# A state sum by accumulated transpositions in a Mamba and mixture-of-experts layer

**Profiler page.** How to read it: one execution, slowest core, us unless ns; L and a number is a source line. 1 busy time by engine, 2 the same in 40 slices (tenths; PEclk the granted TensorE clock), 3 DMA queues, 4 the chain that set the end, 5 groups by cost and what they waited for, 6 DMA issues and landing times.

```text
span 590.3 us, 4982 instructions
## 1 busy us (share of the span) xinstructions
PE 520.0 (88%) x1302; PEld 223.9 (38%) x1302; DVE 478.6 (81%) x640; ACT 358.8 (61%) x559; POOL 480.6 (81%) x302
## 2 busy tenths in 40 slices
PE   7767999789988999889998999879998899976996
PEld 3322443334433344344443444333443434422442
DVE  1149898898959988698977989598986989699594
ACT  3684796648774595637856496736856377642340
POOL 2456899989997799959999699968999599955571
PEclk8786899898998899889998899999998899987999
DMA  6231133443245243433436232451344235331320
GB/s 161 76 107 55 58 107 107 136 106 96 83 120 142 54 113 107 131 84 89 113 101 158 75 97 84 119 137 62 108 103 142 54 98 121 103 111 38 93 84 18
DMA packets 46746, 58.27 MB, mean 99 GB/s; under 512 B 8702, under 2 KB 22270, under 8 KB 46718
## 3 DMA queue, kind: packets, MB, share of 16 engines
q1 hardware_dynamic: 45918, 57.94, 35.8%
q10 hardware_dynamic: 704, 0.02, 0.1%
q0 software_dynamic: 96, 0.00, 0.0%
HBM read 55.33 MB, written 2.62 MB: 98 GB/s over the span
## 4 chain that ended last, share of the span: by engine, by line
PE 44%; DVE 33%; issue 10%; ACT 10%; POOL 1%; POOLq 1%; DMA 1%; DVEq 0%
DVE h_ring L779 19%; PE y_ps L993 18%; PE job_ps L885 5%; DVE bx_dve L759 5%; PE job_ps L938 4%; DVE hid L745 4%; PE job_ps L928 3%; PE job_ps L926 3%; ACT hid L594 3%; PE job_ps L932 3%; PE job_ps L890 2%; DVE hid L750 2%; DVE yz L798 2%; ACT L594 2%; ACT L541 1%
## 5 line engine op out<-in xcount | busy, mean ns | idle before, releaser
L470 POOL TENSOR_TENSOR hc<-h_ring,c_sb 128x1024 f32<-128x1024 f32 x126 | 295.9, 2366 | 24.0 <-DVE h_ring L779 19.1
L612 ACT ACTIVATE decay_ps<-dt,a_neg 128x512 f32<-128x512 f32 x256 | 172.3, 686 | 161.8 <-DVE h_ring L779 161.2
L993 PE MATMUL y_ps<-hc,ident 128*128 128x512 f32 x512 | 247.6, 611 | 0.2 <-POOL hc L470 0.2
L460 POOL TENSOR_TENSOR bx_pool<-dtu,b_sb 128x1024 f32<-128x1024 f32 x60 | 141.7, 2362 | 18.5 <-DVE h_ring L779 17.0
L993 PEld LDWEIGHTS y_ps<-hc,ident 128*128 128x128 f32 x512 | 97.7, 194 | 117.2 <-issue 112.4
L779 DVE TENSOR_TENSOR_SCAN h_ring<-decay_ps,carry,bx_dve 128x512 f32<-128x512 f32 x104 | 127.1, 1264 | 9.1 <-ACT decay_ps L612 9.1
L779 DVE TENSOR_TENSOR_SCAN h_ring<-decay_ps,carry,bx_pool 128x512 f32<-128x512 f32 x88 | 107.4, 1261 | 4.2 <-ACT decay_ps L612 4.2
L759 DVE TENSOR_TENSOR bx_dve<-b_ps,dtu 128x1024 f32<-128x1024 f32 x68 | 81.6, 1201 | 17.1 <-PE b_ps L974 16.9
L943 PE MATMUL job_ps<-xn_t,w 128*128 128x512 f32 x80 | 47.3, 674 | 24.7 <-DVE hid L745 23.0
L745 DVE TENSOR_TENSOR hid<-job_ps,hid 128x512 f32<-128x512 f32 x40 | 27.2, 681 | 39.2 <-ACT hid L594 39.2
L926 PE MATMUL job_ps<-xn_t,w_in 128*128 128x512 f32 x64 | 43.1, 792 | 9.2 <-ACT xz L541 8.4
(11 more groups left out here) (88 smaller groups left out, 489.4 us busy)
## 6 DMA issues: line engine op xcount, KB each, us to landing
c_sb<-bc_rows SPq DMA_DIRECT2D x128, 256.0 KB, 3.5
b_sb<-bc_rows SPq DMA_DIRECT2D x60, 256.0 KB, 4.5
x_t<-in_L_attn_x_dram SPq DMA_DIRECT2D x8, 256.0 KB, 5.4
x_res<-in_L_attn_x_dram SPq DMA_DIRECT2D x8, 256.0 KB, 5.8
out_dram<-out_sb SPq DMA_DIRECT2D x8, 256.0 KB, 2.2
w<-in_L_ffn_routed_w_dram SPq DMA_DIRECT2D x3, 256.0 KB, 3.0
bc_rows<-bc_sb SPq DMA_DIRECT2D x8, 64.0 KB, 1.6
w_in<-in_L_attn_W_in_dram SPq DMA_DIRECT2D x1, 256.0 KB, 3.5
```

The source lines that it names most:

```text
L460: pool.tensor_tensor(bx_pool[:, i % BX_POOL_RING], dtu[:, c % 2], b_sb[:, i % B_RING].unsqueeze(1).to_broadcast([P, KD, CHUNK]), ALU.mult) ...
L470: pool.tensor_tensor(hc[:, g % Y_RING], h_ring[:, :, g % H_RING], c_sb[:, g % C_RING].unsqueeze(1).to_broadcast([P, KD, CHUNK]), ALU.mult) ...
L612: nc.scalar.activation(decay_ps[:, k], dt[:, c % 2, k], ACT.Exp, scale=a_neg[:, k, s:s + 1]).then_inc(s_decay, 1)
L993: ins = mm(y_ps[:, k], ident[:], hc[:, g % Y_RING, k], start=False, stop=(s == STATES - 1))
```

**Old kernel.**

| | before |
|---|---|
| median time | 588.09 us |
| the profiled execution's own time | 592.08 us |
| its span | 590.3 us |
| PE busy | 520.0 us (88%) |
| VectorE (DVE) busy | 478.6 us (81%) |
| GpSimd (POOL) busy | 480.6 us (81%) |
| ScalarE (ACT) busy | 358.8 us (61%) |
| busy in the turn from 254 to 322 us | PE 62.85, DVE 58.88, ACT 44.02, POOL 60.99 us |
| granted TensorE clock, that turn | 0.95 |
| chain that ended last | PE 44%, DVE 33%, issue 10%, ACT 10% |

**Reference program.**

```python
xn = layernorm(x)                                  # x: 2 x 2048 x 128
xz = xn @ W_in + b_in                              # 2 x 256 inner channels
x_proj, z = split(xz, 2); u = silu(x_proj)
Bm, Cm = split(u @ W_x + b_x, 2)                   # 16 states each
dt = softplus(u @ W_dt + b_dt)
def step(h, inp):                                  # scanned over 2048 tokens
    u_t, dt_t, B_t, C_t = inp
    h = h * exp(dt_t[..., None] * A) + (dt_t * u_t)[..., None] * B_t[:, None, :]
    y_t = einsum('bds,bs->bd', h, C_t) + D_param * u_t
    return h, y_t
out = x + (y * silu(z)) @ W_out + b_out
out += top-2-of-8 experts (SwiGLU, 64 wide, softmaxed gates) + 2 shared experts, on xn
```

**Change tried.** For chunks 0 to 6 the state sum in `y_ps` is kept with the tokens on the partitions: each 128x128 block of `hc` is transposed on TensorE and the transpositions accumulate in PSUM, 8 for a state. The summand D*u is made by ScalarE in SBUF (`skip`) and transposed likewise. Once a chunk, ScalarE copies `y_ps` to `yz` and TensorE turns it back with 8 transpositions into `y_ps`, on which `finish_y` now waits. Chunk 7 keeps the old form. The ring of states goes from 12 to 8, that of `hc` from 6 to 7.

```diff
@@ -32,7 +32,7 @@
 POOL_B_LAST = [1, 5, 9, 13]
 
 DVE_C_LAST = [13, 15]
-C_RING, Y_RING, B_RING, BX_DVE_RING, BX_POOL_RING, H_RING = 4, 6, 2, 3, 2, 12
+C_RING, Y_RING, B_RING, BX_DVE_RING, BX_POOL_RING, H_RING = 4, 7, 2, 3, 2, 8
 CARRY = 4
 assert H_RING % CARRY == 0 and STATES % CARRY == 0
 N_FIRST, N_SECOND, N_WEIGHTS, N_SMALL = 3, 1 + PARTS, 11, 4
@@ -50,7 +50,7 @@
 
 LOAD_B, SPREAD_B, BX, DECAY, SCAN, KEEP, LOAD_C, TIMES_C, SUM = 0, 0, -1, -3, -4, -4, -4, -5, -8
 
-STATS, RSTD, NORM, FINISH_Y, TOP2, DIFF, RATIO, TOTAL, GATES, SILU_XZ = 2, 2, 4, 7, 8, 8, 9, 10, 10, 10
+STATS, RSTD, NORM, READ_Y, TURN_Y, FINISH_Y, TOP2, DIFF, RATIO, TOTAL, GATES, SILU_XZ = 2, 2, 4, 7, 7, 7, 8, 8, 9, 10, 10, 10
 SAVE_BC, PART_1, REST_1, PART_2, REST_2, PART_3, DTU, SILU_UP = 13, 12, 13, 14, 15, 15, (14, 15), 19
 LOAD_X = 8
 
@@ -131,6 +131,11 @@
 
 C_BY_POOL = [(c, s) for c in range(CHUNKS) for s in range(STATES) if s not in dve_c(c)]
 C_POOL_N = {key: i for i, key in enumerate(C_BY_POOL)}
+
+
+def turned(c):
+
+    return c < CHUNKS - 1
 
 
 def state(c, s):
@@ -226,6 +231,7 @@
         soft = sb("soft", [P, KD, CHUNK])
         dt = sb("dt", [P, 2, KD, CHUNK])
         dtu = sb("dtu", [P, 2, KD, CHUNK])
+        skip = sb("skip", [P, KD, CHUNK])
         yz = sb("yz", [P, KD, CHUNK])
         o_t = sb("o_t", [D, CHUNK])
         out_sb = sb("out_sb", [P, NT, D])
@@ -315,6 +321,9 @@
         s_hc = sem("hc_ready")
         s_hc_dve = sem("hc_by_dve")
         s_sum = sem("summed")
+        s_skip = sem("skip_ready")
+        s_yread = sem("y_read_by_tokens")
+        s_yback = sem("y_turned_back")
         s_yz = sem("yz_ready")
 
         s_O = sem("out_proj_done")
@@ -612,6 +621,19 @@
                     nc.scalar.activation(decay_ps[:, k], dt[:, c % 2, k], ACT.Exp,
                                          scale=a_neg[:, k, s:s + 1]).then_inc(s_decay, 1)
 
+            def skip_term(c):
+                if c >= 1:
+                    act.wait_ge(s_sum, STATES * (c - 1) + 1)
+                for k in range(KD):
+                    nc.scalar.activation(skip[:, k], xz[:, c % 2, k], ACT.Copy, scale=d_par[:, k:k + 1]
+                                         ).then_inc(s_skip, 1)
+
+            def read_y(c):
+                if c >= 1:
+                    act.wait_ge(s_O, c)
+                act.wait_ge(s_sum, STATES * (c + 1))
+                nc.scalar.copy(yz[:], y_ps[:]).then_inc(s_yread, 1)
+
             def keep_carry(c, s):
                 first = s + 1 - CARRY
                 i = state(c, first) % H_RING
@@ -641,6 +663,8 @@
                     d, s = at_state(turn, slot, KEEP)
                     if real(d) and carried(d) and (s + 1) % CARRY == 0:
                         keep_carry(d, s)
+                    if slot == READ_Y and real(turn - 1) and turned(turn - 1):
+                        read_y(turn - 1)
                     if out_at("read", turn, slot) is not None:
                         out_rows(out_at("read", turn, slot))
                     if real(turn):
@@ -683,6 +707,8 @@
                             part_2(n)
                         if slot == PART_3:
                             part_3(n)
+                            if turned(n):
+                                skip_term(n)
                         if slot == PART_3 and n == 0:
                             input_projection(n, 2, ACT.Identity)
                             input_projection(n, 3, ACT.Identity)
@@ -794,7 +820,10 @@
                     dve.wait_ge(s_zsilu, 1)
                 else:
                     dve.wait_ge(s_xz, 2 * KD * (c + 1))
-                dve.wait_ge(s_sum, STATES * (c + 1))
+                if turned(c):
+                    dve.wait_ge(s_yback, c + 1)
+                else:
+                    dve.wait_ge(s_sum, STATES * (c + 1))
                 V.tensor_tensor(yz[:], y_ps[:], xz[:, c % 2, KD:], ALU.mult).then_inc(s_yz, 1)
 
             def add_residual(c):
@@ -973,13 +1002,26 @@
                     pe.wait_ge(s_bxd, i)
                 mm(b_ps[:], selector[:, s], parts[:, c % 2], start=True, stop=True).then_inc(s_Bps, 1)
 
+            def turn_tokens(src, first, last):
+
+                for t in range(NT):
+                    for k in range(KD):
+                        at = (t % 2) * INNER + k * P
+                        ins = mm(y_ps[:, t // 2, at:at + P], src[:, k, t * P:(t + 1) * P], ident[:],
+                                 start=first and t % 2 == 0 and k == 0, stop=last and t % 2 == 1 and k == KD - 1,
+                                 is_transpose=True, skip_group_check=True)
+                return ins
+
             def add_skip(c):
-                if c == 0:
-                    pe.wait_ge(s_diag, KD)
                 if c > 0:
                     pe.wait_ge(s_yz, c)
-                for k in range(KD):
-                    mm(y_ps[:, k], d_diag[:, k], xz[:, c % 2, k], start=True, stop=False)
+                if turned(c):
+                    pe.wait_ge(s_skip, KD * (c + 1))
+                    turn_tokens(skip, True, False)
+                else:
+                    pe.wait_ge(s_diag, KD)
+                    for k in range(KD):
+                        mm(y_ps[:, k], d_diag[:, k], xz[:, c % 2, k], start=True, stop=False)
 
             def sum_states(c, s):
                 g = state(c, s)
@@ -989,9 +1031,20 @@
                     pe.wait_ge(s_hc_dve, dve_c(c).index(s) + 1)
                 else:
                     pe.wait_ge(s_hc, C_POOL_N[c, s] + 1)
+                if turned(c):
+                    ins = turn_tokens(hc[:, g % Y_RING], False, s == STATES - 1)
+                else:
+                    for k in range(KD):
+                        ins = mm(y_ps[:, k], ident[:], hc[:, g % Y_RING, k], start=False, stop=(s == STATES - 1))
+                ins.then_inc(s_sum, 1)
+
+            def turn_back(c):
+                pe.wait_ge(s_yread, c + 1)
+                y_t = yz[:].rearrange("p k (h i) -> p (k h) i", h=2)
                 for k in range(KD):
-                    ins = mm(y_ps[:, k], ident[:], hc[:, g % Y_RING, k], start=False, stop=(s == STATES - 1))
-                ins.then_inc(s_sum, 1)
+                    for t in range(NT):
+                        ins = nc.tensor.transpose(y_ps[:, k, t * P:(t + 1) * P], y_t[:, t, k * P:(k + 1) * P], ident[:])
+                ins.then_inc(s_yback, 1)
 
             warm_up()
             for turn in turns:
@@ -1010,6 +1063,8 @@
                             for job, when in slots_of(m).items():
                                 if when == at and job not in ("O0", "P0", "--"):
                                     front_job(m, job)
+                    if slot == TURN_Y and real(turn - 1) and turned(turn - 1):
+                        turn_back(turn - 1)
                     if slot == REST_1 and real(n):
                         take_part(n, 0)
                     for step, tiles in EXPERT_STEPS.items():
```

**Outcome.** New time over old: 1.020, so slower.

The changed kernel takes 600.77 us (median of 4 runs, 598.40 to 601.45) against 588.66 us before: 1.020 times as long, 95% interval 1.0165 to 1.0231. So it is slower beyond the noise; whether by a full 2%, the interval leaves open. The forecast was 592 us, slower, with 601 us as its upper end: the measured time lies 0.2 us inside.

A forecast was written before the change was run, and what follows sets the result against it. The prediction took VectorE to set the turn: -1.7 us of gain and +2.6 us of new wait make +0.9 us for each of seven turns, about +6 us, giving 592 us, range 579 to 601 us.

The forecast's parts named there:

- TensorE gets 0.6 us a state or more: State sum on TensorE: about 1.7 us becomes about 1.1 us with eight transpositions, some 10 us off a 68 us turn.
- At most 1.7 us a turn of it reaches the end: VectorE's waits behind TensorE: only 4.7 + 4.0 us over five turns, so the gain is at most about 1.7 us a turn.
- A new wait of 2.6 us a turn, absorbed by nothing: VectorE's multiplication by silu(z): stands about 2.6 us until y is turned back near 330.0, where VectorE is full.
- ScalarE's D*u falls into idle time: ScalarE's two products for D*u, about 1.2 us a turn, were claimed to fall in its idle time.
- the forecast's sum: Over seven turns: -1.7 us gain plus 2.6 us new wait gives +0.9 us a turn, about +6 us in all.
- The ring of 8 is deep enough: Ring of states cut to 8: claimed deep enough for a lag of one slot.

**Why the forecast of slower was right, and its size too small.**

The main cause of the loss is a new wait of VectorE. The copy of y by ScalarE and the turning back by TensorE stand in a relay behind VectorE's scan, with xn_t's copy and the router's products in between, and VectorE comes to its multiplication by silu(z) before y is back: 16.7 us in seven chunks, where it had no such wait. Three measurements show it. Without copy and turning back the kernel took 579.93 us in place of 600.77. With the multiplication one slot later and no work left out, the wait was 0.8 us and the time 574.33 us. With the turning back merely moved ahead of the router's products, the wait was 6.4 us and the time 585.76 us. The same later slot in the kernel before gave only 2.7 us (586.50 us), so it is not the slot that is better.

The direction was right for the reason given, but that the stated range held the result, with 0.2 us to spare, owes something to luck: the forecast was 592 us, 3.9 us more than before, and the change measured 12.1 us.

Point by point:

- *TensorE gets 0.6 us a state or more.* It did: 1.17 us, against 1.82 us for the old form in the last chunk of the same kernel and 1.93 us in the kernel before. Busy time fell from 520.0 to 457.3 us in all. The transpositions alone, back to back at a granted clock of 1.00, took 1.91 us for 16. The page "TensorE: Matmul & The Clock Gate" of the Trainium skill, section "Part 4: PE-mode transpose", gives about 275 ns for one transposition in a kernel's context (of bf16); the median here, for fp32, is 273 ns, and since they overlap, eight took 1.04 us and not 2.2.
- *At most 1.7 us a turn of it reaches the end, since VectorE stands no longer than that behind TensorE, though the chain gave TensorE 44%.* By the medians this held. Between 50 and 526 us VectorE's waits for B and for the output's rows were 11.1 us before and none after, 1.6 us a turn. And with the multiplication one slot later in both kernels, where next to nothing of the new wait is left (0.8 us), the transposing form beats the old one by 586.50 - 574.33 = 12.2 us, 1.7 us a turn (on two chips, on which the kernel before took 589.19 and 588.94 us). By the profiled spans it is 14.9 us, of which 2.4 us are VectorE's busy time. The chain named the last releaser; VectorE's waits told how much behind it was slack. GpSimd, too, was busy 31.8 of 32 us from 340 to 372 us, a stretch in which the chain of the kernel before ran almost wholly through TensorE.
- *A new wait of 2.6 us a turn, absorbed by nothing.* Measured 2.4 us on average, 0.61 to 3.65. It came at the end in full: with the turning back ahead of the router's products the wait fell by 10.3 us and the span by 12.6 us. The longest wait came where TensorE had stood idle for 2.86 us; the router's products then took 1.66 for 1.03 us and the eight transpositions, at a granted clock of 0.50, 1.95 for 1.07 us. The copy of y took 1.00 us and not 1.1. At the higher clock alone the wait would have been about 1.9 us a turn, by the estimate that the lower one made 3.4 of the 16.7 us; so the size of 2.6 us was nearly met with the help of a term that the forecast did not have.
- *ScalarE's D*u falls into idle time.* This is the step that failed. In the stretch in which the softplus is made, ScalarE now runs without a gap, and the two products, 1.23 us, stand directly ahead of a decay for which VectorE waits 0.79 us:

```profile
363.19 0.13 ACT carry L641
363.32 0.58 ACT parts L584
363.90 1.23 ACT skip L628 x2
365.13 0.58 ACT decay_ps L621
```

(chain of waits of the changed kernel, start us, us.) In the kernel before, ScalarE had a gap of 1.25 us there, in which it waited for TensorE:

```profile
359.06 0.69 ACT L575 ACTIVATE parts<-job_ps,bias_x 120x512 bf16<-120x512 f32 x1 [1.25 <-PE job_ps L963]
```

With the faster TensorE that gap is gone, and D*u took the time that it had left free. With D*u on TensorE the decays' wait fell from 21.6 to 16.7 us and the time from 600.77 to 594.11 us, with a scatter of 9 us among the runs. So the forecast's sum, -1.7 + 2.6 = +0.9 us a turn or +6 us, lacked a term of up to 1 us a turn. The term hangs on the order around it: with the multiplication one slot later the waits for decays were 22.6 us in the transposing form, D*u on ScalarE included, and 23.0 us in the old one, so there it cost nothing that shows.
- *The ring of 8 is deep enough.* It is: the rings alone gave a ratio of 1.0018 (0.9988 to 1.0047).

That the sum of +6 us equals the difference of the two profiled spans, 6.3 us, is chance. VectorE's waits over the seven turns make about -11 (B and output) + 16.7 (turned-back y) + 4.4 (decays), some +10 us; what brings the spans nearer together are mainly 3.4 us of waits near the start, which the profiled execution of the kernel before had, and which the same kernel with only the multiplication moved did not have.

What stays open: the medians differ by 12.1 us and the spans by 6.3. The profiled execution of the kernel before took 3.4 us more than its median, which fits those waits in size; that of the changed kernel took 2.4 us less than its median, and this is not explained. D*u's term by the medians (6.7 us) is larger than by the spans (3.3 us).

The lower granted clock (0.87 for 0.93 over the whole kernel) has a share that no run isolated; it is not the main cause, since the kernel took 579.93 us at 0.877 without copy and turning back. Besides its part in the new wait, ScalarE's reading of the input projection waited 9.3 us for TensorE in the changed kernel, before 5.5; in the chunk after 340 us, two products behind a pause took 2.09 us there against 1.13 us before. From 340 to 372 us the clock was 0.89, before 1.00, but TensorE was also busy for 27.0 in place of 31.6 us there. The page "TensorE: Matmul & The Clock Gate" of the Trainium skill, section "Part 4: PE-mode transpose", says that a transposition doesn't count as busy time for the clock gate in the way a product does. This trace can't tell the two apart.

**What to carry to other kernels.**

A share in the chain of waits is no price: ask what the engine that is nearly full waits for in that stretch, and take the sum of those waits as the size of the gain: here 11.1 us of them against 12.2 us gained, while TensorE lost 63 us of busy time. When a result gets a longer way (a copy and a turn on two more engines), place its consumer where the consumer has other work meanwhile. Here one slot made 600.8 us into 574.3 us. And look at each engine's order behind every step of the relay, since an unrelated operation in between (here the router's products and a copy) counts almost in full: 1.5 us of wait a chunk came back when the turning back no longer stood behind them. An engine's idle time in the profile before is not free for new work either, if a faster neighbour will close it and something awaited stands behind it.

**What was unexpected of the hardware.**

VectorE's comparison for the gates, 64 elements a partition with both inputs in SBUF, took from 0.20 to 1.94 us, and in the two places shown it ended within 0.15 us of the GpSimd operation that ran beside it. In the changed kernel:

```profile
341.76 2.34 POOL L469 TENSOR_TENSOR bx_pool<-dtu,b_sb 128x1024 f32<-128x1024 f32 x1
...
342.29 1.90 DVE L759 TENSOR_TENSOR pick<-iota,top_f 128x64 f32<-128x64 f32 x1
```

and with the multiplication one slot later:

```profile
192.68 2.38 POOL L469 TENSOR_TENSOR bx_pool<-dtu,b_sb 128x1024 f32<-128x1024 f32 x1
194.98 0.20 DVE L759 TENSOR_TENSOR pick<-iota,top_f 128x64 f32<-128x64 f32 x1
```

Ends: 344.10 and 344.19; 195.06 and 195.18. The page "SBUF — State Buffer" of the Trainium skill, section "SBUF: two separate sides", says that a VectorE instruction with two SBUF inputs and a GpSimd instruction that reads SBUF contend for a shared pair of ports as for an exclusive lock, so that the later one is blocked until the other ends; these rows agree. VectorE's scans, running beside GpSimd with their decay in PSUM, kept to 1.2 to 1.3 us. With a shift of one slot such encounters became fewer, and the comparison cost 7.6 us less in all in the changed kernel and 6.7 us less in the kernel before. That is not the same as time gained: the kernel before got only 2.7 us shorter, while VectorE's waits for decays grew by 5.8 us, and no run isolates what the 7.6 us were worth in the changed one.
